# Pieces of the second layer's projection weights loaded one unit sooner, ahead of the first tile's value copies

### Which function is being tuned?

```python
xn = _layernorm(x)
x = x + attn(xn) + ffn(xn)

# attn: 16 heads of 8, 64 landmarks
attn2_inv = _moore_penrose_pinv(attn2, 6)      # six dependent iterations of 64x64 products
out = attn1 @ (attn2_inv @ (attn3 @ v))

# ffn: six layers, each a local attention (16 heads of 64, windows of 32) and a gated MLP
for i in range(6):
    x = attn_layer(shift_tokens(x), Wqkv[i], q_scale[i], k_scale[i], Wo[i]) + x
    x = ffn_layer(shift_tokens(x), ln_g[i], ln_b[i], W1[i], b1[i], W2[i], b2[i]) + x

# attn_layer begins with
qkv = x @ Wqkv                                  # 128 x 3072 weights in each layer
```

### Which lines change?

The second layer's (`layer == 1`) pieces are issued at `i - 3` in place of `i - 2`. Pieces 0 to 3 are issued at unit 0 (before: 0 to 2 at unit 0, and piece 3 at unit 1), piece 4 at unit 1 (before: unit 2) and piece 5 at unit 2 (before: unit 3). At unit 1 the piece's issue, with its wait for the buffer, stands ahead of the fourteen copies of the first tile. The other layers are as they were.

```diff
                             for layer in range(1, DEPTH):
                                 s = u.g - 2 * FIRST[layer - 1]
                                 for i in range(PIECES):
-                                    if max(0, 2 * FIRST[layer - 1] + i - 2) == u.g:
+                                    if max(0, 2 * FIRST[layer - 1] + i - (3 if layer == 1 else 2)) == u.g:
                                         load_wqkv(sp, layer, i)
```

### What did one profiled run look like?

How to read it: one execution, slowest core, us unless ns; L and a number is a source line. 1 busy time by engine, 2 the same in 40 slices (tenths; PEclk the granted TensorE clock), 3 DMA queues, 4 the chain that set the end, 5 groups by cost and what they waited for, 6 DMA issues and landing times.

```text
span 722.8 us, 26811 instructions; the slowest of 8 cores (717.5 to 722.8 us)
## 1 busy us (share of the span) xinstructions
PE 663.6 (92%) x10189; PEld 538.4 (74%) x10189; DVE 590.7 (82%) x1462; ACT 551.8 (76%) x1181; POOL 460.1 (64%) x457
## 2 busy tenths in 40 slices
PE   0779979599999999999999999999999999999997
PEld 0457657487877878888888887878877888887686
DVE  4875547367899899998999899998889999999984
ACT  1834545246788899889998899988999888888765
POOL 0491016144787788887888878778888876666331
PEclk9988998899999999999999999999999999999999
DMA  6610010210243332253322533225322322222200
GB/s 186 128 30 1 1 46 27 78 46 19 60 119 90 90 89 62 60 150 94 93 70 70 151 97 99 69 57 155 101 76 61 105 75 60 62 60 60 60 2 20
DMA packets 41552, 53.88 MB, mean 75 GB/s; under 512 B 13012, under 2 KB 19154, under 8 KB 41426
## 3 DMA queue, kind: packets, MB, share of 16 engines
q1 hardware_dynamic: 41426, 52.17, 26.9%
HBM read 19.31 MB, written 0.33 MB: 27 GB/s over the span
## 4 chain that ended last, share of the span: by engine, by line
PE 72%; issue 4%; ACT 4%; DVE 3%; SPq 1%; POOL 1%; DMA 0%; ACTq 0%; DVEq 0%; POOLq 0%
PE psum L1498 9%; PE psum L1511 9%; PE psum L1420 8%; PE psum L1380 7%; PE psum L1389 6%; PE psum L1382 6%; PE psum L1381 6%; PE psum L1527 4%; PE psum L1396 4%; PE psum L1458 3%; PE psum L1481 3%; PE psum L1470 2%; PE psum L1414 2%; PE psum L1475 1%; PE psum L1596 1%
## 5 line engine op out<-in xcount | busy, mean ns | idle before, releaser
L1143 DVE TENSOR_TENSOR rc<-psum,tab 128x512 f32<-128x512 f32 x124 | 85.7, 691 | 21.0 <-issue 16.3
L858 POOL TENSOR_TENSOR qkn<-rc,r 128x512 f32<-128x512 f32 x62 | 64.8, 1045 | 59.4 <-DVE r L1267 47.8
L892 POOL TENSOR_TENSOR rc<-rc,rs 128x512 f32<-128x512 f32 x62 | 79.4, 1280 | 34.7 <-DVE rs L1143 34.7
L864 POOL TENSOR_TENSOR rc<-rc,rs 128x512 f32<-128x512 f32 x62 | 79.5, 1283 | 13.3 <-DVE rs L1143 13.3
L1380 PE MATMUL psum<-wqkv_hi,xs_hi 128*128 128x512 f32 x186 | 85.2, 458 | 2.0 <-DVE rs L1143 1.5
L1143 DVE TENSOR_TENSOR rs<-psum,tab 128x512 f32<-128x512 f32 x124 | 84.4, 680 | 0.0
L906 POOL TENSOR_TENSOR e<-e,rden 128x512 f32<-128x512 f32 x62 | 64.7, 1044 | 27.6 <-DVE rden L1234 27.6
L1213 DVE TENSOR_REDUCE ss<-sq 128x16 f32<-128x1024 f32 x62 | 75.0, 1209 | 0.3 <-issue 0.3
L871 POOL TENSOR_TENSOR qkn<-rc,r 128x512 f32<-128x512 f32 x62 | 64.8, 1044 | 15.5 <-PE psum L1396 7.7
L1382 PE MATMUL psum<-wqkv_hi,xs_lo 128*128 128x512 f32 x186 | 73.7, 396 | 0.0
L1381 PE MATMUL psum<-wqkv_lo,xs_hi 128*128 128x512 f32 x186 | 73.3, 394 | 0.0
(11 more groups left out here) (189 smaller groups left out, 1685.4 us busy)
## 6 DMA issues: line engine op xcount, KB each, us to landing
v<-vtok SPq DMA_DIRECT2D x186, 128.0 KB
stage<-in_L_ffn_Wqkv SPq DMA_DIRECT2D x36, 256.0 KB, 4.0
v<-vtok SPq DMA_DIRECT2D x124, 64.0 KB, 2.0
wo_sb<-in_L_ffn_Wo SPq DMA_DIRECT2D x6, 512.0 KB, 6.1
w_sb<-in_L_ffn_W SPq DMA_DIRECT2D x6, 341.0 KB, 4.9
xtok<-in_hidden SPq DMA_DIRECT2D x2, 512.0 KB, 5.3
consts<-in_constants SPq DMA_DIRECT2D x1, 849.0 KB, 10.8
w_sb<-in_L_ffn_W SPq DMA_DIRECT2D x6, 128.0 KB
```

The source lines that it names most:

```text
L864: nc.gpsimd.tensor_tensor(whole, whole, rs[:, u.half, 1, :, :, :].rearrange("p h f d -> p (h f d)"), ALU.add)\
L892: nc.gpsimd.tensor_tensor(whole, whole, rs[:, u.half, 0, :, :, :].rearrange("p h f d -> p (h f d)"), ALU.add)\
L1143: last = nc.vector.tensor_tensor(out, by_head, tab[:, u.layer % 2, i, u.t:u.t + 1, :].rearrange("p t (f d) -> p t f d", f=2) .broadcast_to ...
```

### What were the times without the change?

| what | us |
|---|---|
| median of 3 runs | 724.87 (724.12 to 726.1) |
| the profiled execution's own time | 724.61 |
| its span, slowest core (all cores: 717.5 to 722.8) | 722.8 |
| TensorE matmul busy, whole span | 663.6 (92%) |
| TensorE busy from 104 to 123 us | 17.57 of 19 |
| from 123 to 136 | 4.96 of 13 |
| from 136 to 156 | 19.55 of 20 |
| from 156 to 186 | 29.43 of 30 |
| from 186 to 690 | 489.27 of 504 |
| granted TensorE clock in these five stretches, share of full speed | 0.82, 0.89, 0.90, 1.00, 1.00 |

### What was expected?

The prediction took the kernel around the change to be bound by one load, not arithmetic: 724.87 - 7.85 (TensorE's wait) - 1.0 (slow matmuls after it) = 716.0 us, range 714.3 to 718.3.

### What happened to the run time?

New time over old: 0.9885, so faster.

| | before | after |
|---|---|---|
| median, us | 724.88 (724.12 to 726.1) | 716.38 (715.07 to 718.86) |
| ratio, 95% interval | | 0.9885 [0.9855, 0.9915] |
| profiled execution's own time, us | 724.61 | 715.07 |
| its span, slowest core, us | 722.8 (core 2) | 713.2 (core 0) |
| span of core 2, us | 722.8 | 711.8 |

The kernel is 8.5 us faster; by the interval, 6.2 to 10.5 us. The rows ahead of the prediction are of core 2, the slowest core before; what follows is core 2 of the kernel after, so that one core is set against itself. Executions in which the cores of one die were granted a lower clock (means of 0.85 to 0.96, against 0.99 on the other die), two of the four of the first experiment (753.66 and 772.01 us) and one of the twelve of the third (746.26), are left out of every comparison.

What follows compares the result with a forecast made beforehand.

Steps and rivals of the forecast that it cites:

- The mechanism: Fifth piece's load, behind the copies on SyncE, holds ScalarE's conversion and then a copy TensorE needs: 7.85 us idle before 135.98.
- the copies' place, not their traffic: SyncE around unit 1: issued ahead of the copies near 111 us, the piece lies there by about 115; copies still start near 123.
- the clock: 64 matmuls after TensorE's wait, 3.6 us against a pace of 1.9: up to 1.7 us more to gain, 1.0 counted.
- the shift would reach the end: From the stall to the last units TensorE is busy nearly without a gap, so the gain should reach the end on all cores.
- The way to no gain that the forecast feared most: Inverse's products, released early, wait for other engines or a lower clock; time stays at 724.5 us; 0.04 for within 0.3%.

Runs made afterwards that it cites:

- the first experiment: Kernel before, with the second layer's fifth piece issued at unit 1 behind the wait for the first tile's values but ahead of its copies: 716.26 and 718.45 us.
- the third: Kernel before, stall kept, with 32 matmuls of unread results put just ahead of TensorE's waiting product: 724.27 us beside 725.74, ratio 0.9979 [0.9969, 0.9989].

### Why was the prediction right?

It forecast 716.0 us (714.3 to 718.3), faster, from one load that stood too late in SyncE's order. The measured time is 716.38, against 724.88 before.

The main cause: in the kernel before, the load of the second layer's fifth weight piece stood in SyncE's program order behind the ten copies of the first tile's values, was issued at 131.06 us, landed 3.10 us later, and held ScalarE for 8.30 us at a conversion whose result is not needed until the second layer. Behind that conversion, in ScalarE's order, stood a copy for the landmark inverse, and TensorE waited 7.85 us for it; on all eight cores the wait was 6.88 to 7.85 us. The change issues the piece at 110.03 us (the forecast had near 111), and the wait is gone on all eight. The forecast spoke of fourteen copies; they are ten, and the times it worked with were read from the trace, so nothing in its sum hangs on the count.

**The mechanism was right, and it is ScalarE's order that makes the lateness cost something.** With the load left as late as before, and only its conversion put later on ScalarE, the kernel took 716.12 us beside 725.74 (ratio 0.9872 [0.9853, 0.9891]): the same gain. On the page "PSUM — Partial Sum Buffer" (section "Engine vs sequencer instructions") the Trainium skill states that ScalarE's queue is strictly first in, first out; the trace agrees, with ScalarE idle for 8.30 us at the conversion and the copy for the inverse run only after it.

**That the copies' place, not their traffic, was the delay, was right.** The forecast moved the issue to near 111 us without charging the load or the copies for each other. With the load issued at 124.77 us, right ahead of the copies, it landed in 2.8 us, ScalarE waited 0.33 us, and the kernel took 716.26 and 718.45 us in two executions. On the copies' side nothing was lost either: they still start near 122.5 us, and their values are first used at 168.37.

**The term that was mis-sized is the clock.** The forecast saw that 64 products after the wait took 3.6 us where 1.9 was the pace before it, put up to 1.7 us on that, and counted only 1.0, on the argument that VectorE's and ScalarE's steps between the products might show through. They did not: the stretch from the last products ahead of the wait to the next projection shrank by 9.43 us on core 2, of which 7.85 is the wait and 1.58 the rest. That the slow pace was TensorE's granted clock was shown by keeping the wait and filling it with 32 matmuls: the clock behind it stayed at 1.00 (0.61 before, from 136 to 141 us), the same products took 2.26 us in place of 3.61, and the kernel became 1.5 us faster (724.27 beside 725.74; 0.8 to 2.2) although ScalarE still waited 8.07 us. The Trainium skill's page "TensorE: Matmul & The Clock Gate" (section "Part 1: The HAM clock gate") states that the engine has two clock levels, 1.2 and 2.4 GHz, and falls to the lower one when idle; the trace agrees, 0.61 being a mean over a stretch that began at the lower level.

**That the shift would reach the end was right.** From the projection behind the stall to the end of the span it is 583.2 us before and 582.5 after on core 2. The way to no gain that the forecast feared most, that the products released early would wait for other engines or for a lower clock, did not occur: after the change TensorE's longest wait from 104 to 186 us is 0.7 us, and from 123 to 136 it is busy 12.78 of the 13 us, at a granted clock of 1.00.

**That the figure was met so closely is partly luck.** The forecast took off 8.85 us, and the median fell by 8.5. But it counted the longest wait of the eight cores (7.85; the mean is 7.35) and too little for the clock (1.0; the rest of the stretch is 1.55 in the mean), and the two errors have opposite signs. In the two profiled executions the stretch shrank by 8.20 to 9.43 us, 8.9 in the mean of the cores, and behind it every core of both kernels took 582.5 to 583.2 us. What remains is when a core reaches the stretch: between 123.5 and 127.6 us before, and between 124.8 and 127.4 after. That scatter shifts the slowest core's end (core 2 before, core 0 after), and the profiled pair differs by 9.54 us. Whether the same spread makes the medians differ by 8.5 no trace shows, as one execution of each kernel was profiled.

### What carries over to other kernels?

When an engine waits for a transfer, look at two orders: what stands ahead of the transfer on the queue that issues it, and what stands behind the waiting instruction on the engine that waits. Either one can be mended here: the load moved ahead of ten issues, or the conversion that nobody needs yet moved behind the work that somebody does. Count with a stall of TensorE the slow products behind it as well, here 1.6 us on top of 7.85, and read both together from a product ahead of the stall to the first different operation behind it, before and after the change.

### What was not expected of the hardware?

Ten issues in a row held SyncE for longer than a load takes to land. A copy's issue took 0.59 to 0.61 us, one of them 1.89, ten together 7.7 (123.37 to 131.06), while the 256 KB load that stood behind them landed in 3.1. The Trainium skill's page "DMA: Bandwidth & Descriptors" (section "Issuing engines are not separate DMA queues") calls the sequencer's time to start a DMA usually small relative to the DMA itself. For a single copy the trace agrees (0.59 to 0.61 us, where the first copies landed 2.0 us after their issue); the sum of ten is not small, and it set when the next load went out. Why one issue took 1.89 us is open.

Matmuls whose results nobody reads paid for themselves: the same wait cost 1.35 us less in the products behind it (3.61 to 2.26) when TensorE had such matmuls to do, at a granted clock of 1.00 against 0.61.
